# Cross-attention on one core: a new order of the score products, and the place of one wait among them

## The chip, the cores and the metric

The kernel runs on one core of a Trainium2 chip. The metric is the device time of one execution in microseconds, as the median of several runs; lower is better. TensorE (PE in the profile) multiplies matrices into PSUM, VectorE (DVE), ScalarE (ACT) and GpSimd (POOL) work element by element, and SyncE (SP) issues the DMAs. Each engine runs its own list of instructions in order and waits for the others by semaphores.

## What is computed

One cross-attention layer with 8 heads for 8 batches of 256 queries of width 256 and 256 keys of width 192. The mask of the inputs is all ones.

```python
Q = (img_embed @ Wq).reshape(B, -1, H, D).transpose(0, 2, 1, 3)
K = (sent_embed @ Wk).reshape(B, -1, H, D).transpose(0, 2, 1, 3)
V = (sent_embed @ Wv).reshape(B, -1, H, D).transpose(0, 2, 1, 3)
score = jnp.einsum('bhqd,bhkd->bhqk', Q, K) / math.sqrt(D)
score = jnp.where(mask, score, -jnp.inf)
attn = jax.nn.softmax(score, axis=-1)
ctx = jnp.einsum('bhqk,bhkd->bqhd', attn, V).reshape(B, -1, H * D)
out = ctx @ Wo + img_embed
# then a layer norm over the last axis, times gamma, plus beta
```

## The kernel before

The weights are folded once: Wq and Wk of a head into a matrix A (`fold_A`), Wv and Wo into C (`fold_C`, one call for two heads). A score is then x A ctx^T, an output is attn ctx C. To keep float32 accuracy with faster products, each operand is split into a high part (float32r, made by ScalarE's `hi_part`) and a low part (what the high part leaves out, made by a subtraction on VectorE or GpSimd, `lo_part`), and a product is the sum of hi x hi, hi x lo and lo x hi.

The work is cut into 32 steps, numbered t: 8 batches (b) times 4 pairs of heads (j). Steps 0 to 5 are written out, steps 6 to 29 are six passes of a loop of four steps, and steps 30 and 31 with the tail are written out again. TensorE's step t is: `scores(t)`, 20 products into the two banks score_bank[0] and [1], one for each head of the pair; `query_products(t + 1)`, 18 products into gU_bank and gL_bank, the queries times A for the next step; `output_products(t - 4)`, 18 products; in steps 0 to 3 one `fold_C`, its last 8 products on line L368; and `context_products(t - 3)`, 20 products (from step 3 on). A loop step thus has 76 products.

The context has 192 rows: 128 lower ones (names with L) and 64 upper ones (names with U). In `scores`, each of the two halves q of a head's bank (128 queries each) gets five products. Two use the tile gU, which holds the upper rows' high and low part together; two use gL_hi; one uses gL_lo. In these the g tiles are the stationary operand (they are loaded as weights, LDWEIGHTS in the trace) and ctxT_hi or ctxT_lo is the moving one. In steps 0 to 4 the three tiles are parts of g_early, so all bear that name. The names in the trace are `score_bank<-ctxT_hi,gL_lo`: output, moving operand, stationary operand.

Who makes the g tiles of step t + 1, in step t: ScalarE makes the high parts from gU_bank and gL_bank (semaphore g_hi_done, three counts a step). VectorE makes the low parts: two halves of gU (`gU_lo_part`), then gL_lo (`gL_lo_part`), each on line L759, with one count of g_split each. TensorE's scores wait for g_hi_done of 3t + 3 and g_split of 3t + 2 before the first product, and for g_split of 3t + 3, which is the end of gL_lo, before the first product that uses it. After the last product of a head, scores_done goes up, and VectorE forms neg_scores and the row maxima from that head's bank (`maxima`, L813).

VectorE's list in one step, in order: the low part of tL (of step t - 4), maxima of head 0, the sum for tU, the inverse of the row sum, maxima of head 1, the low part of tU, another inverse, the transpose of the first head's probabilities into `squares` (L834; SyncE carries them through memory), in the first step of a batch the centring of the previous batch's output, then `gU_lo_part` twice and `gL_lo_part`, then the transpose of the second head, and at batch ends the residual and statistics. In steps 0 to 3 the low parts of C (`C_lo_part`) come last.

Of the kernel before, what the change touches and what calls it, by code (L numbers as in the profile page):

```python
# [13 lines left out]
P = 128  # L14
# [13 lines left out]
QT = S // P  # L28
# [13 lines left out]
def attention_kernel(nc, xT, x, ctxT, ctx, mask, wqT, wkT, wvT, wo, gamma, beta, out, scratch):  # L42
    es = ExitStack()
    with es:
        def sb(name, shape, dt=F32):
            return es.enter_context(nc.sbuf_tensor(name, shape, dt))

        def bank(name, shape):
            return es.enter_context(nc.psum_tensor(name, shape, F32))

        def sem(name):
            return es.enter_context(nc.semaphore(name))
# [27 lines left out]
        ctxT_hi = sb("ctxT_hi", [P, 2, KV], F32R)  # L80
        ctxT_lo = sb("ctxT_lo", [P, 2, KV], F32R)
# [36 lines left out]
        def g_tiles(t):  # L118

            if isinstance(t, int) and t < EARLY:  # L120
                return tuple(g_early[:, n] for n in range(3))
            return gL_hi[:], gL_lo[:], gU[:]

        score_bank = [bank("score_bank0", [P, QT, KV]), bank("score_bank1", [P, QT, KV])]
# [57 lines left out]
        g_hi_done = sem("g_hi_done")  # L182
        g_split = sem("g_split")
# [140 lines left out]
        def _(pe):  # L324
            def split_products(into, pairs, first=True, last=True, shared=False):

                for n, (stationary, moving) in enumerate(pairs):
                    ins = nc.tensor.matmul(into, stationary, moving, start=first and n == 0,  # L328
                                           stop=last and n == len(pairs) - 1, skip_group_check=shared)
                return ins  # L330
# [60 lines left out]
            def scores(t, j, b, heads=(0, 1)):  # L391

                L_hi, L_lo, U = g_tiles(t)

                if j == 0:

                    pe.wait_ge(ctxT_split, b + 1)
                def products(hh, q, names, first=False):

                    rows = slice(q * P, (q + 1) * P)  # L400
                    hi, lo, up = L_hi[:, hh, rows], L_lo[:, hh, rows], U[:, hh, rows]
                    pairs = {"up": (up, ctxT_hi[:, 1, :]), "up_lo": (up, ctxT_lo[:, 1, :]),
                             "hi": (hi, ctxT_hi[:, 0, :]), "hi_lo": (hi, ctxT_lo[:, 0, :]),
                             "lo": (lo, ctxT_hi[:, 0, :])}
                    return split_products(score_bank[hh][:, q, :], [pairs[name] for name in names],
                                          first=first, last="lo" in names, shared=True)

                pe.wait_ge(g_hi_done, 3 * t + 3)
                pe.wait_ge(g_split, 3 * t + 2)
                for hh in heads:  # L410
                    for q in range(QT):
                        products(hh, q, ["up", "up_lo", "hi", "hi_lo"], first=q == 0)
                    if hh == 0:

                        pe.wait_ge(g_split, 3 * t + 3)
                    for q in range(QT):
                        ins = products(hh, q, ["lo"])
                    ins.then_inc(scores_done, 1)

            def transposes(t):  # L420
# [111 lines left out]
            def step(t, j, b, folds=()):  # L532

                jb, bb = (j - LAG) % PAIRS, b - 1 if j < LAG else b
                ja, ba = (j + 1) % PAIRS, b + 1 if j == PAIRS - 1 else b
                scores(t, j, b)
                query_products(t + 1, ja, ba)
                if not (isinstance(t, int) and t < OUT_LAG):
                    output_products(t - OUT_LAG, j, b - 1)
                for pair in folds:  # L540
                    fold_C(pair)
                if not (isinstance(t, int) and t < LAG):
                    context_products(t - LAG, jb, bb)
# [15 lines left out]
            with pe.Fori(1, B - 1) as b:  # L559
# [3 lines left out]
                step(PAIRS * b + 5, 1, b + 1)  # L563
            step(STEPS - 2, 2, B - 1)
            scores(STEPS - 1, 3, B - 1)

            output_lowers(STEPS - 5, 3, B - 2)
# [591 lines left out]
```

## Time and profile before

| | |
|---|---|
| median of 3 runs | 315.35 us (315.15 to 315.68) |
| profiled execution | 315.15 us |
| its span | 313.3 us |
| TensorE busy | 306.4 us, 98% |
| VectorE busy | 253.2 us, 81% |
| ScalarE busy | 221.7 us, 71% |
| GpSimd busy | 181.5 us, 58% |
| mean granted clock of TensorE | 0.995 of full speed |

The span runs from the first to the last recorded instruction; 1.85 us of the profiled execution lie outside it. TensorE shows as two engines: PE is the products, PEld the loads of their stationary operands. Both overlap: a product's record is longer than the distance to the next one's start, so starts are compared, not durations.

### The profile page before, as it was taken

How to read it: one execution, taken by the hardware profiler on the slowest of the kernel's cores; microseconds unless marked ns; L12 is line 12 of the kernel's file. 1: busy time of each engine (PE TensorE's matmuls, PEld its weight loads, DVE VectorE, ACT ScalarE, POOL GpSimd, SP SyncE). 2: the span in 40 equal slices, each digit the busy share in tenths (PEclk: the TensorE clock that was granted, in tenths of full speed). 3: DMA queues.
4: the chain of work that ended last, by engine and by line, in shares of the span. 5: the costliest groups of instructions: out<-in, count | busy, mean ns of one | idle time of the engine just before them, and what ended most of it. 6: DMA issues, size and time to landing. Idle time of an engine off the chain costs nothing.

```text
span 313.3 us, 8037 instructions
## 1 busy us (share of the span) xinstructions
PE 306.4 (98%) x2574; PEld 299.9 (96%) x2574; DVE 253.2 (81%) x721; ACT 221.7 (71%) x601; POOL 181.5 (58%) x183
## 2 busy tenths in 40 slices
PE   8999999999999999999999999999999999999993
PEld 7998888999999999999999999999999999999992
DVE  0467778778999879988998889988998899985786
ACT  2446677778877887678777797678767887777640
POOL 1123476556864587558864586458755686458212
PEclk9999999999999999999999999999999999999998
DMA  7996444463353653574445555364455446440101
GB/s 256 363 406 240 138 134 152 143 218 122 87 178 124 212 166 118 175 238 147 134 126 184 162 165 154 141 224 134 135 189 160 148 154 184 139 156 9 36 0 67
DMA packets 46911, 50.27 MB, mean 160 GB/s; under 512 B 3504, under 2 KB 37040, under 8 KB 46896
## 3 DMA queue, kind: packets, MB, share of 16 engines
q1 hardware_dynamic: 46608, 49.56, 47.9%
q10 hardware_dynamic: 288, 0.52, 0.7%
q8 instruction: 8, 0.13, 0.2%
q14 instruction: 7, 0.06, 0.1%
HBM read 32.24 MB, written 17.83 MB: 160 GB/s over the span
## 4 chain that ended last, share of the span: by engine, by line
PE 95%; DMA 2%; DVE 1%; SPq 1%; issue 0%; POOLq 0%; POOL 0%
PE score_bank L328 24%; PE out_bank L328 19%; PE gL_bank L328 14%; PE tL_bank L328 14%; PE tU_bank L328 9%; PE gU_bank L328 7%; DMA wq_raw<-in_wqT 2%; PE spare_bank L328 1%; PE spare_bank L362 1%; PE tL_bank L362 1%; PE tL_bank L344 1%; PE tU_bank L344 1%; PE out_bank L368 1%; PE tU_bank L368 1%; PE out_bank L344 0%; PE spare_bank L344 0%
## 5 line engine op out<-in xcount | busy, mean ns | idle before, releaser
L1038 POOL TENSOR_TENSOR probs<-probs,inv_sum 128x512 f32<-128x512 f32 x64 | 66.7, 1043 | 82.2 <-DVE inv_sum L824 81.9
L633 ACT ACTIVATE probs<-neg_scores,neg_max 128x256 f32<-128x256 f32 x128 | 64.1, 502 | 36.9 <-DVE neg_max L813 36.9
L1061 POOL TENSOR_TENSOR pT_lo<-pT_raw,pT_hi 128x512 fp32r<-128x512 f32 x60 | 76.8, 1303 | 8.6 <-ACT pT_hi L589 8.6
L813 DVE CUSTOM_DVE_ANT_0 neg_scores<-score_bank,mask_bias 128x256 f32<-128x256 f32 x128 | 49.1, 420 | 5.5 <-PE score_bank L328 3.0
L834 DVE STREAM_TRANSPOSE squares<-probs 128x512 f32<-128x512 f32 x60 | 42.4, 706 | 2.9 <-DMA scratch<-squares 2.6
L589 ACT ACTIVATE tL_hi<-tL_bank 128x512 fp32r<-128x512 f32 x31 | 18.6, 599 | 26.5 <-PE tL_bank L328 26.4
L328 PE MATMUL gL_bank<-xT_hi,A_hi 128*128 128x256 f32 x128 | 35.3, 276 | 0.0
L328 PE MATMUL gL_bank<-xT_lo,A_hi 128*128 128x256 f32 x128 | 35.3, 276 | 0.0
L328 PE MATMUL gL_bank<-xT_hi,A_lo 128*128 128x256 f32 x128 | 35.3, 276 | 0.0
L589 ACT ACTIVATE pT_hi<-pT_raw 128x512 fp32r<-128x512 f32 x60 | 34.3, 622 | 0.0
L328 PE MATMUL out_bank<-CL_lo,tL_hi 128*128 128x256 f32 x118 | 32.6, 276 | 0.0
L328 PE MATMUL out_bank<-CL_hi,tL_hi 128*128 128x256 f32 x118 | 32.6, 276 | 0.0
L328 PE MATMUL out_bank<-CL_hi,tL_lo 128*128 128x256 f32 x118 | 32.6, 276 | 0.0
L759 DVE TENSOR_TENSOR tL_lo<-tL_bank,tL_hi 128x512 fp32r<-128x512 f32 x31 | 21.4, 689 | 13.5 <-ACT tL_hi L589 13.4
L328 PE MATMUL score_bank<-ctxT_hi,gU 128*128 128x256 f32 x108 | 29.8, 276 | 0.0
L328 PE MATMUL score_bank<-ctxT_lo,gU 128*128 128x256 f32 x108 | 29.8, 276 | 0.0
L328 PE MATMUL score_bank<-ctxT_hi,gL_hi 128*128 128x256 f32 x108 | 29.8, 276 | 0.0
L328 PE MATMUL score_bank<-ctxT_lo,gL_hi 128*128 128x256 f32 x108 | 29.8, 276 | 0.0
L861 DVE TENSOR_TENSOR tU<-tU_bank,tU_moved 64x256 f32<-64x256 f32 x62 | 26.0, 419 | 1.6 <-ACT tU_moved L674 0.6
L328 PE MATMUL tL_bank<-pT_hi,ctxL_hi 128*128 128x256 f32 (+1 forms) x122 | 24.3, 279 | 0.0
L759 DVE TENSOR_TENSOR gU<-gU_bank,gU 64x256 fp32r<-64x256 f32 x54 | 22.8, 422 | 1.8
L328 PE MATMUL tL_bank<-pT_hi,ctxL_lo 128*128 128x256 f32 (+1 forms) x122 | 24.2, 278 | 0.0
(176 smaller groups left out, 997.7 us busy)
## 6 DMA issues: line engine op xcount, KB each, us to landing
scratch<-squares SPq DMA_DIRECT2D x30, 512.0 KB, 3.2
pT_raw<-scratch SPq DMA_DIRECT2D x120, 128.0 KB, 3.1
xT_raw<-in_xT SPq DMA_DIRECT2D x8, 256.0 KB, 4.6
ctxT_raw<-in_ctxT SPq DMA_DIRECT2D x8, 256.0 KB, 4.8
wo_raw<-in_wo SPq DMA_DIRECT2D x4, 512.0 KB, 13.6
x_res<-in_x SPq DMA_DIRECT2D x8, 256.0 KB, 3.2
out<-y SPq DMA_DIRECT2D x7, 256.0 KB, 2.7
wq_raw<-in_wqT SPq DMA_DIRECT2D x3, 512.0 KB, 7.5
```

The source lines that it names most:

```text
L328: ins = nc.tensor.matmul(into, stationary, moving, start=first and n == 0, stop=last and n == len(pairs) - 1, skip_group_check=shared)
L344: ins = nc.tensor.matmul(dst[:, i * DL:(i + 1) * DL], wq_raw[:, h * DT + d, i * P:(i + 1) * P], wk_raw[:, h * DT + d, :], start=d == 0, st ...
L362: ins = nc.tensor.matmul(lower[:, hh, :], wv_raw[:, h * DT + d, 0:P], wo_raw[:, h * DT + d, :], start=d == 0, stop=d == DT - 1)
L368: ins = nc.tensor.matmul(upper[hh * UP:(hh + 1) * UP, 0, :], wv_raw[:, h * DT + d, P:DL], wo_raw[:, h * DT + d, :], start=d == 0, stop=d = ...
L589: return nc.scalar.activation(dst, src, ACT.Copy)
L633: nc.scalar.activation(probs[j % 2][:, n, :], neg_scores[:, n, :], ACT.Exp, bias=neg_max[:, n:n + 1], scale=-1.0, accum_out=row_sum[:, n:n ...
L759: return nc.vector.tensor_tensor(dst, whole, hi.bitcast(F32), ALU.subtract)
L813: nc.vector.tensor_tensor_reduce(out=neg_scores[:, n, :], in0=score_bank[hh][:, q, :], in1=mask_bias[:], scale=-SCALE, scalar=3.0e38, op0= ...
L834: nc.vector.transpose(squares[:, :, rows, :].rearrange("p s n c -> p n s c"), probs[j % 2][:, rows, :].rearrange("p n (s c) -> p n s c", c ...
L861: nc.vector.tensor_tensor(tU[part, :], places("tU", t)[0][part, hh, :], tU_moved[part, :], ALU.add).then_inc(tU_summed, 1)
L1038: nc.gpsimd.tensor_tensor(probs[j % 2][:, rows, :], probs[j % 2][:, rows, :], inv, ALU.mult) \
L1061: nc.gpsimd.tensor_tensor(pT_lo[j % 2][:, k].rearrange("p hh (q i r) -> p (hh q) i r", q=QT, i=ROWS), pT_raw[j % 2][:, k].rearrange("p i n ...
```

## The change

Only the order of the products in `scores` changes, and with it the place of one wait. Before, a head's eight products with gU and gL_hi for both halves q came first, then the two with gL_lo. Now each half gets its five products in a row. The start flag is now set on the first product of each half, not on that of the first half alone. The wait for gL_lo stands ahead of the first product that uses it in both versions; that is the ninth of head 0 before, and the fifth now.

```diff
@@ -395,26 +395,21 @@
                 if j == 0:
 
                     pe.wait_ge(ctxT_split, b + 1)
-                def products(hh, q, names, first=False):
-
-                    rows = slice(q * P, (q + 1) * P)
-                    hi, lo, up = L_hi[:, hh, rows], L_lo[:, hh, rows], U[:, hh, rows]
-                    pairs = {"up": (up, ctxT_hi[:, 1, :]), "up_lo": (up, ctxT_lo[:, 1, :]),
-                             "hi": (hi, ctxT_hi[:, 0, :]), "hi_lo": (hi, ctxT_lo[:, 0, :]),
-                             "lo": (lo, ctxT_hi[:, 0, :])}
-                    return split_products(score_bank[hh][:, q, :], [pairs[name] for name in names],
-                                          first=first, last="lo" in names, shared=True)
-
-                pe.wait_ge(g_hi_done, 3 * t + 3)
-                pe.wait_ge(g_split, 3 * t + 2)
                 for hh in heads:
+                    if hh == 0:
+
+                        pe.wait_ge(g_hi_done, 3 * t + 3)
+                        pe.wait_ge(g_split, 3 * t + 2)
                     for q in range(QT):
-                        products(hh, q, ["up", "up_lo", "hi", "hi_lo"], first=q == 0)
-                    if hh == 0:
-
-                        pe.wait_ge(g_split, 3 * t + 3)
-                    for q in range(QT):
-                        ins = products(hh, q, ["lo"])
+                        rows = slice(q * P, (q + 1) * P)
+                        hi, lo, up = L_hi[:, hh, rows], L_lo[:, hh, rows], U[:, hh, rows]
+                        split_products(score_bank[hh][:, q, :],
+                                       [(up, ctxT_hi[:, 1, :]), (up, ctxT_lo[:, 1, :]),
+                                        (hi, ctxT_hi[:, 0, :]), (hi, ctxT_lo[:, 0, :])], last=False)
+                        if hh == 0 and q == 0:
+
+                            pe.wait_ge(g_split, 3 * t + 3)
+                        ins = split_products(score_bank[hh][:, q, :], [(lo, ctxT_hi[:, 0, :])], first=False)
                     ins.then_inc(scores_done, 1)
 
             def transposes(t):
```

TensorE's list at the scores of step 3, in the part that is written out; all three g tiles are called g_early there. Before:

```order
L328 MATMUL score_bank0<-ctxT_hi,g_early 128x256 [waits g_split,g_hi_done]
L328 MATMUL score_bank0<-ctxT_lo,g_early 128x256
L328 MATMUL score_bank0<-ctxT_hi,g_early 128x256
L328 MATMUL score_bank0<-ctxT_lo,g_early 128x256
L328 MATMUL score_bank0<-ctxT_hi,g_early 128x256
L328 MATMUL score_bank0<-ctxT_lo,g_early 128x256
L328 MATMUL score_bank0<-ctxT_hi,g_early 128x256
L328 MATMUL score_bank0<-ctxT_lo,g_early 128x256
L328 MATMUL score_bank0<-ctxT_hi,g_early 128x256 [waits g_split]
```

The same place on TensorE after the change:

```order
L328 MATMUL score_bank0<-ctxT_hi,g_early 128x256 [waits g_split,g_hi_done]
L328 MATMUL score_bank0<-ctxT_lo,g_early 128x256
L328 MATMUL score_bank0<-ctxT_hi,g_early 128x256
L328 MATMUL score_bank0<-ctxT_lo,g_early 128x256
L328 MATMUL score_bank0<-ctxT_hi,g_early 128x256 [waits g_split]
```

The second wait for g_split has moved from the ninth product to the fifth.

TensorE's list at the scores of the fourth step of the loop, where gU and gL_lo have names of their own. Before:

```order
L409 REGISTER_ALU [waits g_hi_done]
L328 MATMUL score_bank0<-ctxT_hi,gU 128x256 [waits g_split]
L328 MATMUL score_bank0<-ctxT_lo,gU 128x256
L328 MATMUL score_bank0<-ctxT_hi,gL_hi 128x256
L328 MATMUL score_bank0<-ctxT_lo,gL_hi 128x256
L328 MATMUL score_bank0<-ctxT_hi,gU 128x256
L328 MATMUL score_bank0<-ctxT_lo,gU 128x256
L328 MATMUL score_bank0<-ctxT_hi,gL_hi 128x256
L328 MATMUL score_bank0<-ctxT_lo,gL_hi 128x256
L328 MATMUL score_bank0<-ctxT_hi,gL_lo 128x256 [waits g_split]
L328 MATMUL score_bank0<-ctxT_hi,gL_lo 128x256
```

The same place on TensorE after the change:

```order
L402 REGISTER_ALU [waits g_hi_done]
L328 MATMUL score_bank0<-ctxT_hi,gU 128x256 [waits g_split]
L328 MATMUL score_bank0<-ctxT_lo,gU 128x256
L328 MATMUL score_bank0<-ctxT_hi,gL_hi 128x256
L328 MATMUL score_bank0<-ctxT_lo,gL_hi 128x256
L328 MATMUL score_bank0<-ctxT_hi,gL_lo 128x256 [waits g_split]
L328 MATMUL score_bank0<-ctxT_hi,gU 128x256
L328 MATMUL score_bank0<-ctxT_lo,gU 128x256
L328 MATMUL score_bank0<-ctxT_hi,gL_hi 128x256
L328 MATMUL score_bank0<-ctxT_lo,gL_hi 128x256
L328 MATMUL score_bank0<-ctxT_hi,gL_lo 128x256
```

The first gL_lo product, with its wait, now stands ahead of the second half's four products; the register instruction ahead of the scores is the same.

## Rows read from the trace of the kernel before

**Rows 1.** The page: busy times by engine, and the last chain's shares by engine.
```profile
PE 306.4 (98%) x2574; PEld 299.9 (96%) x2574; DVE 253.2 (81%) x721; ACT 221.7 (71%) x601; POOL 181.5 (58%) x183
...
PE 95%; DMA 2%; DVE 1%; SPq 1%; issue 0%; POOLq 0%; POOL 0%
```

**Rows 2.** The chain in order of time, loop: start us, us, engine, tile, count.
```profile
154.71 2.27 PE score_bank L328 x20
...
157.66 1.36 PE gL_bank L328 x12
...
163.33 2.27 PE score_bank L328 x20
```

**Rows 3.** Waits of weight loads: engine, line, releaser, total us, times, longest us.
```profile
PEld score_bank L328 <- issue: 1.3, 3, 0.5
```

**Rows 4.** Timeline, step 3's scores: start us, us, engine, operation, [idle before, releaser].
```profile
39.55 0.71 DVE L834 STREAM_TRANSPOSE squares<-probs 128x512 f32<-128x512 f32 x1 [0.33 <-DMA scratch<-squares]
...
40.13 0.64 PEld L368 LDWEIGHTS tU_bank<-wo_raw,wv_raw 128*64 128x64 f32 x8 [0.33 <-issue]
...
40.29 0.88 DVE L759 TENSOR_TENSOR g_early<-gU_bank,g_early 64x256 fp32r<-64x256 f32 x2
...
41.20 0.69 DVE L759 TENSOR_TENSOR g_early<-gL_bank,g_early 128x512 fp32r<-128x512 f32 x1
41.28 0.19 PEld L328 LDWEIGHTS score_bank<-ctxT_hi,g_early 128*128 128x128 f32 x1 [0.52 <-issue]
...
41.74 0.19 PEld L328 LDWEIGHTS score_bank<-ctxT_hi,g_early 128*128 128x128 f32 x1
...
42.23 0.19 PEld L328 LDWEIGHTS score_bank<-ctxT_hi,g_early 128*128 128x128 f32 x1
```

**Rows 5.** Timeline, steps 1 and 2: gL_lo on VectorE and score weight loads.
```profile
26.17 0.69 DVE L759 TENSOR_TENSOR g_early<-gL_bank,g_early 128x512 fp32r<-128x512 f32 x1
...
26.85 0.19 PEld L328 LDWEIGHTS score_bank<-ctxT_hi,g_early 128*128 128x128 f32 x1
...
33.41 0.69 DVE L759 TENSOR_TENSOR g_early<-gL_bank,g_early 128x512 fp32r<-128x512 f32 x1
...
33.77 0.19 PEld L328 LDWEIGHTS score_bank<-ctxT_hi,g_early 128*128 128x128 f32 x1 [0.39 <-issue]
...
34.23 0.19 PEld L328 LDWEIGHTS score_bank<-ctxT_hi,g_early 128*128 128x128 f32 x1
```

**Rows 6.** Timeline, steps 9, 13, 29: gL_lo on VectorE, fifth score load.
```profile
93.88 0.69 DVE L759 TENSOR_TENSOR gL_lo<-gL_bank,gL_hi 128x512 fp32r<-128x512 f32 x1
...
94.60 0.19 PEld L328 LDWEIGHTS score_bank<-ctxT_hi,gU 128*128 128x128 f32 x1
...
128.26 0.69 DVE L759 TENSOR_TENSOR gL_lo<-gL_bank,gL_hi 128x512 fp32r<-128x512 f32 x1
...
129.05 0.19 PEld L328 LDWEIGHTS score_bank<-ctxT_hi,gU 128*128 128x128 f32 x1
...
266.07 0.69 DVE L759 TENSOR_TENSOR gL_lo<-gL_bank,gL_hi 128x512 fp32r<-128x512 f32 x1
...
266.87 0.19 PEld L328 LDWEIGHTS score_bank<-ctxT_hi,gU 128*128 128x128 f32 x1
```

**Rows 7.** Timeline, step 27: the same two.
```profile
248.50 0.69 DVE L759 TENSOR_TENSOR gL_lo<-gL_bank,gL_hi 128x512 fp32r<-128x512 f32 x1
...
249.64 0.19 PEld L328 LDWEIGHTS score_bank<-ctxT_hi,gU 128*128 128x128 f32 x1
```

**Rows 8.** Timeline, tail: tL_lo on VectorE and the load that waits for it.
```profile
304.95 0.69 DVE L759 TENSOR_TENSOR tL_lo<-tL_bank,tL_hi 128x512 fp32r<-128x512 f32 x1
...
305.70 0.19 PEld L328 LDWEIGHTS spare_bank<-CL_hi,tL_hi 128*128 128x128 f32 x1 [0.23 <-DVE tL_lo L759]
```

**Rows 9.** Timeline, step 15: end of head 0's products and the VectorE work behind.
```profile
146.84 0.39 PE L328 MATMUL score_bank<-ctxT_hi,gL_lo 128*128 128x256 f32 x2
...
147.43 0.43 DVE L813 CUSTOM_DVE_ANT_0 neg_scores<-score_bank,mask_bias 128x256 f32<-128x256 f32 x1 [0.20 <-PE score_bank L328]
```

## The prediction

> **What bounds the kernel now.** I read the page's busy shares and its chain of waits first. TensorE is busy for 306.4 of the 313.3 us, and 95% of the chain that ended last is TensorE work [rows 1]. Other engines' idle time costs nothing unless TensorE waits for them, so two questions decide: does the change alter the time of TensorE's own stream, and does it make TensorE wait where it did not before?
>
> The chain in order of time shows the stream of one loop step. The 20 score products start at 154.71 us and those of the next step at 163.33 us, so a step takes 8.62 us [rows 2]. Score products go out every 2.27 / 20 = 0.1135 us, those into gL_bank every 1.36 / 12 = 0.1133 us. A single record is longer (0.28 us), because products overlap; the distance between starts is what counts. The list of waits of the weight loads has a score_bank row of three unexplained gaps, 1.3 us together [rows 3]; they are the starts of steps 1, 2 and 3. So TensorE never waits for gL_lo now. What I need is by how much it misses waiting. For that I set, step by step, the end of VectorE's subtraction that makes gL_lo (0.69 us in each row) against the start of TensorE's fifth score weight load. Why the fifth: the order of instructions shows that the wait for g_split, which stood on the ninth product, now stands on the fifth. A product's weights are its stationary operand, here gL_lo, so the load is what must wait.
>
> **The change part by part.** *The reordered products.* The same 20 products per step are issued, with the same operands; nothing is added, and head 0 still ends with its tenth product, when scores_done tells VectorE to go on. The old order changed the half of score_bank it writes three times per head, the new one once. The gL_bank products change half once in twelve and are issued at 0.1133 us, the score products at 0.1135 us [rows 2]. The most that fewer changes could give is 20 x 0.0002 us per step, 32 steps, 0.1 us; the rows differ by rounding, so I take 0. The new start flag on the second half's first product goes with an overwrite instead of a first accumulation; I take 0 as well, since gL_bank's two halves both begin with a start flag and keep the 0.1133 us.
>
> *The wait, four products earlier.* Queued behind it on TensorE is everything; who waits for that is VectorE (neg_scores), but in the first steps it has other work until after head 0 is ready. The wait now needs gL_lo four products, 0.45 to 0.48 us, sooner. The margin is the start of the fifth load minus the end of gL_lo:
>
> Step 3: gL_lo ends at 41.20 + 0.69 = 41.89, the fifth load started at 41.74: margin -0.15 us. The ninth started at 42.23, so the old place had 0.34 us to spare [rows 4].
>
> Step 1: 26.17 + 0.69 = 26.86 against 26.85: -0.01 us. Step 2: 33.41 + 0.69 = 34.10 against 34.23: +0.13 us [rows 5].
>
> The loop: the fourth step of each pass (steps 9, 13, 17, 21, 25, 29) is the tight one, as VectorE's work for it comes after centring the previous batch's output. Step 9: 93.88 + 0.69 = 94.57 against 94.60: +0.03 us. Step 13: 128.95 against 129.05: +0.10 us. Step 29: 266.76 against 266.87: +0.11 us. The three between lie at +0.10 or +0.11 [rows 6]. The least margin of any other step is step 27's: 249.19 against 249.64, +0.45 us [rows 7]. Those steps cost nothing; if VectorE were half a microsecond later they would begin to.
>
> To the end of the VectorE record comes a release latency L until TensorE's load starts. Two rows show it. In step 3 the first score load, which waits for gU's second subtraction, starts at 41.28, and that subtraction ends at 40.29 + 0.88 = 41.17: 0.11 us [rows 4]. In the tail tL_lo ends at 304.95 + 0.69 = 305.64 and the load waiting for it starts at 305.70: 0.06 us [rows 8]. I take 0.085 us, their middle. "Advanced Engine Details and Errata" of the Trainium skill, under Network/Comms, has reading a semaphore from a sequencer at 50 to 100 ns; by an estimate from that page the sum below would be 0.22 to 0.32 us, so trace and page agree.
>
> The sum. Step 3: 0.15 + 0.085 = 0.235 us. Step 9: 0.085 - 0.03 = 0.055 us. Steps 13 to 29: 0 (with L = 0.11, 0.01 each or less). Step 2: 0. Step 1: 0.01 + 0.085 = 0.095 us, but I do not add it. Step 2's first score load starts 0.39 us after the L368 loads before it end; step 3's starts 41.28 - (40.13 + 0.64) = 0.51 us after it, since it is held by gU. VectorE's time there does not come from TensorE: its chain goes back to the transpose at 39.55, which waited for the squares' DMA. So TensorE arriving 0.095 us later just uses up those 0.12 us [rows 4, 5]. After step 3 there is no such slack: the loop's steps follow one another without a gap [rows 2], a delay there moves everything behind, and the other engines' work moves with it. Sum: 0.235 + 0.055 = 0.29 us, say 0.3. With L = 0.06 it is 0.24; with L = 0.11 it is 0.26 + 0.08 + 0.05 = 0.39.
>
> This is a cost on a profiled execution of 315.15 us (span 313.3): 315.45 us. That run stands 0.20 us below the median of the three, 315.35 us, and so the forecast as a median is 315.65 us.
>
> **The rivals.** *Nothing shows (315.35 us).* For it: the sum is under 0.1% and smaller than the spread of the three runs, 0.53 us. Should TensorE be released before VectorE's record ends, L is below zero and step 3's 0.15 us is the most that is left. Against it: both rows of L are positive.
>
> *A late release in the loop (316.46 us; the other side).* Loop waits compare with a register, and both rows of L lie outside the loop. The nearest row inside is from the other direction: the last head-0 product ends at 146.84 + 0.39 = 147.23 and VectorE starts at 147.43, L = 0.20 us [rows 9]. That gives step 3 0.35, step 1 0.21 - 0.12 = 0.09, step 9 0.17 and the five others 0.10 each: 1.11 us. Where it decides: from step 3 on the sum is 7L - 0.38, which passes 0.63 us (0.2%) at L = 0.144 us. Against it: that row is of another pair of engines, and a product's end is modelled, so part of the 0.20 us may be no latency. The old order tells nothing here, as its wait was always met 0.34 us or more ahead.
>
> *The wait stops the loads from running ahead (319.0 us).* Each load starts with the product before it. If a wait that was satisfied only recently forced one load to stand alone, a step would lose one spacing of 0.113 us; over 32 steps, 3.6 us. The rule stands in "TensorE: Matmul & The Clock Gate" of the Trainium skill, under Step-by-step: what each phase is for: the queue pulls weight loads ahead of running products, which a wait could cut short. Against it: the old order has the same wait in the same 32 steps, where it costs nothing, and step 3's loads one to five take 0.46 us, five to nine, with the wait at their end, 0.49 [rows 4]. Whatever a met wait costs, it costs before and after alike.
>
> *The order of products is itself faster.* The 0.1 us above is all that the rows allow; to pass 0.2% something outside them would be needed. That the compiler leaves the order as it was is excluded by the instruction order.
>
> **How the numbers follow.** About 0.2%, 0.63 us, is what a measurement of this kernel can tell from no change. The stall of some 0.2 to 0.4 us gets 62%, nothing at all 18%, late release 12%, the lost run-ahead 2%, another mishap that costs 2%, something faster 4%. The first two lie within 0.2%: 80% same, 16% slower, 4% faster. The range: at the low end nothing at all less some of the spread of runs, 315.0 us; at the high end late release with L = 0.20, 316.5 us.
>
> **What would show it.** Right: in the new profile the fifth score load of step 3 starts some 0.24 us later than its rhythm, at 0.06 to 0.11 us after the end of gL_lo; step 9 shows a gap of under 0.1 us; all other loop steps show an unbroken spacing of 0.113 us and the same 8.61 or 8.62 us; step 3's first load stays near 41.28 us. Wrong: gaps in steps 13 to 29 of 0.1 us each (late release), a gap in every step (lost run-ahead), a score spacing other than 0.1135 us, or step 3's start moved along with step 1's stall.

## The result, and the profile after

The changed kernel takes 323.22 us (median of 4 runs, 323.14 to 323.62); the kernel before, on the same chip, 315.51 us (315.15 to 315.77). That is a ratio of 1.0248, with an interval of 1.0230 to 1.0266: 7.7 us slower, and outside the predicted range of 315.0 to 316.5 us. The profiled execution took 323.15 us, with a span of 321.3 us. Some kernels below have two groups of times about 8 us apart at no lower granted clock, and for those every run is listed.

The page of the kernel after: busy times, and the last chain by engine, which answer to [rows 1].

```profile
PE 314.5 (98%) x2574; PEld 308.1 (96%) x2574; DVE 253.1 (79%) x721; ACT 221.9 (69%) x601; POOL 181.1 (56%) x183
...
PE 95%; DMA 2%; DVE 1%; SPq 1%; POOLq 0%; issue 0%; POOL 0%
```

The 2,574 products are the same, and TensorE's busy time has grown by 8.1 us. Its share of the span is 98% as before. The other engines' busy times are the same within 0.4 us. So TensorE does not wait longer, it works longer, and a busy share cannot show that. The list of waits says the same; of the kernel after, the weight loads' row for score_bank that answers to [rows 3] (total us, times, longest us):

```profile
PEld score_bank L328 <- issue: 1.2, 3, 0.4
```

What did grow is the distance between the starts of products. The chain of the kernel after in order of time (start us, us, what), which answers to [rows 2]:

```profile
157.37 2.36 PE score_bank L328 x20
...
160.44 1.41 PE gL_bank L328 x12
...
166.32 2.36 PE score_bank L328 x20
```

Score products now go out every 2.36 / 20 = 0.118 us and gL_bank products every 1.41 / 12 = 0.118 us; before it was 0.1135 and 0.1133. The gL_bank products were not touched by the change at all. A step takes 8.95 us instead of 8.62.

To see where this begins, I counted products in stretches of TensorE's work without other gaps. The windows of the kernel before (stretch, its us, busy us with the products that overlap the stretch, granted clock of TensorE as a share of full speed, DMA share, GB/s):

```profile
54.00:94.00 40.00, 40.00 (x355) 1.00 0.46 150
95.00:135.00 40.00, 40.00 (x355) 1.00 0.50 159
...
250.00:290.00 40.00, 40.00 (x356) 1.00 0.41 129
```

The same windows of the kernel after:

```profile
54.00:94.00 40.00, 40.00 (x356) 1.00 0.47 149
95.00:135.00 40.00, 40.00 (x342) 1.00 0.46 155
...
250.00:290.00 40.00, 40.00 (x342) 1.00 0.43 137
```

Up to 94 us the two are equal. Behind it the kernel after has 342 products in 40 us where the kernel before has 355 (two or three of each count were already running at the stretch's start, so 40 us divided by the count is up to 1% below the spacing). The granted clock is 1.00, the higher of its two levels (2.4 GHz), in all of them. The DMA share is lower in one slow window and higher in the other (0.46 for 0.50, 0.43 for 0.41), so it does not go with the spacing. Only one thing lies between the windows: step 9, the tight step of [rows 6]. The timeline of the kernel after there (start us, us, engine, line, operation):

```profile
94.17 0.69 DVE L754 TENSOR_TENSOR gL_lo<-gL_bank,gL_hi 128x512 fp32r<-128x512 f32 x1
...
94.65 0.28 PE L328 MATMUL score_bank<-ctxT_lo,gU 128*128 128x256 f32 x1
...
94.77 0.19 PEld L328 LDWEIGHTS score_bank<-ctxT_lo,gL_hi 128*128 128x128 f32 x1
...
94.88 0.28 PE L328 MATMUL score_bank<-ctxT_lo,gL_hi 128*128 128x256 f32 x1
94.91 0.19 PEld L328 LDWEIGHTS score_bank<-ctxT_hi,gL_lo 128*128 128x128 f32 x1
95.00 0.30 PE L328 MATMUL score_bank<-ctxT_hi,gL_lo 128*128 128x256 f32 x1
...
95.14 0.28 PE L328 MATMUL score_bank<-ctxT_hi,gU 128*128 128x256 f32 x1
...
95.26 0.28 PE L328 MATMUL score_bank<-ctxT_lo,gU 128*128 128x256 f32 x1
```

gL_lo ends at 94.17 + 0.69 = 94.86 us and the fifth load starts at 94.91; the loads ahead of it start with products, at 94.77 and 94.88, and this one is 0.03 us late. That is the stall predicted for step 9, at about half its predicted length. Ahead of it products start 0.11 us apart, behind it 0.12, and so it stays. By the unrounded starts it is 113.3 ns for 363 products and 117.8 ns for the following 1,724. 1,724 x 4.5 ns = 7.8 us: this is the whole loss. Before, 113.3 ns held for 2,089 products, from 53.46 to 290.3 us.

The kernel before has all of these rhythms too. Its chain in order of time:

```profile
19.07 2.60 PE score_bank L328 x20
...
51.23 2.39 PE score_bank L328 x20
...
54.30 1.36 PE gL_bank L328 x12
...
298.13 2.36 PE score_bank L328 x20
...
302.14 1.41 PE tL_bank L328 x12
```

The scores of step 4, whose weights lie in g_early, go at 2.39 / 20 = 0.120 us; the loop behind them at 0.1133; the tail, behind other interruptions, at 0.118. So the theory was: TensorE's stream has several lasting rhythms, and an interruption, however short, can change it for another.

### The profile page after: what moved, and what is told of

It is laid out like the page before. It is cut to its first block, busy times and chain, and to the rows that moved or that the text cites. A ratio compares the mean times of both kernels' runs of the same rounds, so it can differ in the third digit from the quotient of the medians.

```text
span 321.3 us, 8037 instructions
## 1 busy us (share of the span) xinstructions
PE 314.5 (98%) x2574; PEld 308.1 (96%) x2574; DVE 253.1 (79%) x721; ACT 221.9 (69%) x601; POOL 181.1 (56%) x183
## 4 chain that ended last, share of the span: by engine, by line
PE 95%; DMA 2%; DVE 1%; SPq 1%; POOLq 0%; issue 0%; POOL 0%
PE score_bank L328 24%; PE out_bank L328 19%; PE gL_bank L328 14%; PE tL_bank L328 14%; PE tU_bank L328 9%; PE gU_bank L328 7%; DMA wq_raw<-in_wqT 2%; PE spare_bank L328 1%; PE spare_bank L362 1%; PE tL_bank L362 1%; PE tL_bank L344 1%; PE tU_bank L344 1%; PE out_bank L368 1%; PE tU_bank L368 1%; PE out_bank L344 0%; PE spare_bank L344 0%
## 5 line engine op out<-in xcount | busy, mean ns | idle before, releaser
L328 PE MATMUL score_bank<-ctxT_hi,gL_lo 128*128 128x256 f32 x108 | 30.1, 279 | 0.0
```

## The experiments

**1. Take the stall away.** From the kernel after; VectorE makes gU's second part and gL_lo ahead of centring:

```diff
-                if ends is not None and j == 0:
-                    centre(ends)
                 gU_lo_part(t + 1, 0)
                 gU_lo_part(t + 1, 1)
                 gL_lo_part(t + 1)
+                if ends is not None and j == 0:
+                    centre(ends)
```

> The new order of products, but VectorE makes gU and gL_lo ahead of centring the previous output in the tight step (9, 13, ...), which gives gL_lo over 1 us of margin there. In the trace of the new order TensorE's starts are 113.3 ns apart up to step 9, where the fifth load waits 0.03 us, and 117.8 ns apart in everything after. Theory A (a short stall throws TensorE's stream into a slower rhythm that then lasts): no stall in the loop, 113.3 ns up to the transposes of the tail, 315.5 to 316.0 us. Theory B (the new order itself, with its start flags, is slow once something starts it): about 323 us.

Measured: 324.50 us, 1.0293 (1.0276 to 1.0310); my theory's value missed. The stall for gL_lo is gone, but the edit made another: centring now delays tU_lo. Waits, a timeline row of the first of them, and windows of this kernel:

```profile
PEld out_bank L328 <- DVE tU_lo L754: 2.7, 6, 1.1
```

```profile
101.00 0.19 PEld L328 LDWEIGHTS out_bank<-CU_hi,tU_hi 128*128 128x128 f32 x1 [1.09 <-DVE tU_lo L754]
```

```profile
54.00:99.00 45.00, 45.00 (x399) 1.00 0.46 148
102.00:136.00 34.00, 34.00 (x291) 1.00 0.47 156
...
210.00:243.00 33.00, 33.00 (x294) 1.00 0.49 162
```

The first window covers step 9 and keeps 45 / 399 = 0.113 us, where the kernel after had lost it. Behind the first wait it is 34 / 291 = 0.117, and behind the fourth 33 / 294 = 0.112. By the unrounded starts, products go 117.8 ns apart behind five of the six waits and 113.3 ns apart behind the fourth. So a wait can also lead back to 113.3 ns. This run alone does not exclude theory B, as all its slow stretches have the new order; experiment 2 does.

**2. The old order with the early wait**, from the kernel before:

```diff
                         products(hh, q, ["up", "up_lo", "hi", "hi_lo"], first=q == 0)
-                    if hh == 0:
-                        pe.wait_ge(g_split, 3 * t + 3)
+                        if hh == 0 and q == 0:
+                            pe.wait_ge(g_split, 3 * t + 3)
```

> The old order of products, with only the wait for gL_lo moved up to the fifth product, which does not need it. Theory A: the stall at step 9 comes back and with it 117.8 ns for the rest, 323 us. Theory B: the old order keeps 113.3 ns, 315.5 to 315.9 us.

Measured: 323.1, 322.99, 322.96 and once 315.19 us. Order and start flags are those of before, so theory B cannot explain the loss. The slow rhythm begins again at step 9, from a stall of 0.02 us (timeline of this kernel); the chain's gL_bank row of step 16 shows it lasting:

```profile
94.13 0.69 DVE L759 TENSOR_TENSOR gL_lo<-gL_bank,gL_hi 128x512 fp32r<-128x512 f32 x1
...
94.87 0.18 PEld L328 LDWEIGHTS score_bank<-ctxT_hi,gU 128*128 128x128 f32 x1
```

```profile
160.39 1.41 PE gL_bank L328 x12
```

The run at 315.19 us has the same instructions and no loss. Its trace was not taken, so whether it had the stall is not known. It probably did: in the five traces where no wait stands on the fifth product of step 9 and its spacing is 113.3 ns (before, 3, 4, 7 and 12), the fifth load starts 0.02 to 0.04 us after the end of gL_lo, and a held load needed 0.05 us.

**3 and 4. One stall alone**, from the kernel before, in step 5 and in step 30:

```diff
                 for hh in heads:
+                    if hh == 1 and isinstance(t, int) and t == 5:
+                        pe.wait_ge(max_done, 4 * t + 1)
```

> The old kernel with a single added stall of some 0.8 us: in step 5 TensorE waits ahead of head 1 for VectorE's first maximum of head 0. Theory A: 0.8 us for the stall, and some 2,000 products behind it 4.5 ns slower each, 9 us: about 325 us. Theory B, or a rhythm that comes back by itself: 316.3 us. If only very short stalls do it, also 316.3 us.

> The same single stall in step 30 instead of step 5. Theory A: 0.8 us and only the 110 or so products up to the transposes, where the slow rhythm began anyway, 0.5 us: about 316.8 us, 8 to 9 us less than with the stall in step 5. Theory B: 316.3 us, the same as with the stall in step 5.

Measured, step 5: 316.6, 316.96, 325.0 and 325.62 us. Step 30: 317.08 us (316.13 to 317.53), 1.0051 (1.0034 to 1.0068). The profiled run of step 5 is that of 316.6 us; its timeline shows the wait, its windows the rhythm ahead of it and behind it:

```profile
62.28 0.19 PEld L328 LDWEIGHTS score_bank<-ctxT_hi,gU 128*128 128x128 f32 x1 [0.87 <-DVE neg_max L816]
```

```profile
54.00:61.00 7.00, 7.00 (x65) 1.00 0.48 134
63.00:103.00 40.00, 40.00 (x356) 1.00 0.44 143
```

Here the 113.3 ns came back. By its times, the same stall in the same kernel costs either little more than itself or some 8 to 9 us on top; from 62.3 us to the loop's end there are 228 us / 0.1133 = 2,012 products, and 4.5 ns for each is 9.1 us. With hardly any products behind it (step 30), no run pays that, while the expectations of 316.3 and 316.8 us lie too close together for those runs to decide between them. That the two long runs went at 117.8 ns is inferred from their time; their traces were not taken.

The traces of the kernel after and of experiments 1 to 4 and 8 show eleven stalls in steps 5 to 30 (six of them in experiment 1). By the unrounded starts, eight (0.02 to 1.09 us long) are followed by 117.8 ns and three (0.15, 0.87 and 0.87 us) by 113.3 ns. So a stall gives the slow rhythm often, not always, and a longer one not more surely.

**5, 9 and 10. Where the operands lie.** Why do the early scores go at 120 ns? The tensors allocated behind eps_col and power_col (8 bytes per partition each) lie 16 bytes off those ahead of them: g_early, ctxT, xT and CL against gL, gU, A and tL. In experiment 5 both columns are allocated after rstd, in 9 only power_col is (8 bytes off), in 10 a gap of 16 bytes is added (32 off):

```diff
         eps_col = sb("eps_col", [P, QT])
         power_col = sb("power_col", [P, QT])
+        gap = sb("gap", [P, 4])
```

> The old kernel with the two 8-byte columns eps_col and power_col stored elsewhere, so that g_early and the tiles behind it no longer lie 16 bytes off. In all traces so far the score products of steps 0 to 4, whose weights are g_early, start 120 ns apart, and what follows them starts 113.3 ns apart, each time. If it is the 16 bytes that make the 120 ns, and the 120 ns that lead to 113.3 ns behind, then steps 0 to 4 show 113.3 or 117.8 ns, and the loop takes the rhythm that the last stall before it happens to leave: runs of about 315 us or of about 324 us, either. If the 120 ns have another cause, nothing changes: 315.3 us in every run.

> The old kernel with only eps_col ahead of g_early and the tiles behind it, so they lie 8 bytes off instead of 16. What the runs so far show: products whose weights and moving operand lie alike (both 16 off, or both 0 off) start 120 ns apart; where one lies 16 bytes off the other, 113.3 or 117.8 ns. If only alike or not alike matters, this kernel takes 315.3 us, as at 16 bytes. If the 16 bytes are a unit of the memory, 8 bytes count as alike and every product takes 120 ns: 329.8 us.

> The old kernel with 16 bytes more ahead of g_early, so that it and the tiles behind it lie 32 bytes off. If the places repeat every 32 bytes, this is the same as no offset at all: 120 ns for every product and 329.8 us. If they don't: 113.3 ns in the loop and 315.3 us.

Measured: 329.81 us, 1.0456 (1.0439 to 1.0474) with no offset; 322.68 us, 1.0231 (1.0212 to 1.0250) with 8 bytes; 329.70 us, 1.0454 (1.0435 to 1.0473) with 32. The last two are of two runs each. The expectation of 5 had neither the value nor the reason, the measured time of 9 fell between its two values, and 10 came in at the first of its two. Chains of the three in that order, gL_bank in a loop step:

```profile
164.41 1.44 PE gL_bank L326 x12
```

```profile
161.69 1.40 PE gL_bank L326 x12
```

```profile
164.22 1.44 PE gL_bank L329 x12
```

With 0 or 32 bytes every product of the loop takes 1.44 / 12 = 0.120 us, with 8 about 0.117, with 16 (the kernel before) 0.1133. What counts is the position of the weights against that of the moving operand, and 32 bytes are the same as none; other distances were not tried. Early scores take 120 ns because g_early and ctxT both lie behind the two columns.

"TensorE: Matmul & The Clock Gate" of the Trainium skill, under Step-by-step: what each phase is for, says that "Loading the next tile's weights doesn't steal SBUF read bandwidth from the running matmul." These runs do not fit that well: the same loads and products take 6% longer by the place of their operands alone, and here the measurement decides. That the load and the moving operand hinder each other as they are read would explain it, but no run shows where the time goes.

**6 and 11. The new order with some products alike.** If a row of alike products leads into 113.3 ns, the new order must lose little but the scores' own 120 ns once these are alike, stall or not. From the kernel after; in 11 only gU moves, in 6 gL_hi and gL_lo as well:

```diff
-        gU = sb("gU", [P, 2, S], F32R)
...
         power_col = sb("power_col", [P, QT])
+        gU = sb("gU", [P, 2, S], F32R)
```

> The new order, with gL_hi, gL_lo and gU stored behind the two small columns, 16 bytes off, like g_early. If the 20 score products of a step then start 120 ns apart and lead back to 113.3 ns, the stall at step 9 no longer lasts: the other 56 products of a step start 113.3 ns apart, the scores cost 20 x 6.7 ns x 27 = 3.6 us, and every run takes about 319 us, less than the 323 us of the new order although nothing in it does less. If the slow rhythm stays, or the offset means nothing: 323 us or more.

> The new order with gU alone stored 16 bytes off, like ctxT_hi and ctxT_lo, so that 8 of a step's 20 score products have weights and moving operand alike, in pairs. If a pair is enough to lead the stream back to 113.3 ns, the stall at step 9 costs one step at most and the pairs 8 x 6.7 ns x 27 = 1.4 us: 317.0 us in every run. If it takes a longer row of them: 323 us or a little more.

Measured: 319.03 us, 1.0116 (1.0099 to 1.0133), and 316.82 us, 1.0044 (1.0029 to 1.0060); both were expected. Chains of 6 and of 11, one loop step each:

```profile
165.24 2.40 PE score_bank L328 x20
...
168.32 1.36 PE gL_bank L328 x12
```

```profile
164.52 2.32 PE score_bank L328 x20
...
167.52 1.36 PE gL_bank L328 x12
```

Only the scores pay, 0.120 or 0.116 us each, and everything behind them goes at 0.1133. In 11 the layout wins back 6.4 of the 7.7 us with the changed order kept. But the values were right for less than the reason: neither trace has a stall in the loop. Slower scores leave VectorE more time; step 9 of 6, in the timeline, has a margin of 95.47 - (94.53 + 0.69) = 0.25 us:

```profile
94.53 0.69 DVE L754 TENSOR_TENSOR gL_lo<-gL_bank,gL_hi 128x512 fp32r<-128x512 f32 x1
...
95.47 0.19 PEld L328 LDWEIGHTS score_bank<-ctxT_hi,gL_lo 128*128 128x128 f32 x1
```

So 6 and 11 do not test whether alike products mend a stall in the loop. Step 1 of the kernel after has such a case: its scores are alike, one of them was held, and the queries behind them go at 1.36 / 12 = 0.1133 us (its chain in order of time):

```profile
26.86 2.61 PE score_bank L328 x20
...
30.15 1.36 PE gL_bank L328 x12
```

By the unrounded starts this holds in steps 0 to 4 of all ten traces with g_early at this place (before, after, 1 to 4, 6 to 8 and 11): behind the alike scores the query products go 113.2 to 113.4 ns apart, in every one of the 50 steps.

**7 and 8. Half of the change.** From the kernel after, with the old code of the scores in some steps only: in 7 where j == 1 (the tight steps), in 8 in all others.

```diff
+                if j == 1:
+                    ...
+                    return
                 for hh in heads:
```

> The new order in all steps but those with j = 1 (1, 5, 9, 13, ..., 29), which keep the old one. Theory A (the stall of 0.03 us at step 9 is the cause): no stall in the loop, 315.3 to 315.7 us in every run. Theory B (the new order of the products or their start flags): two thirds or more of the loss stays, about 321 us.

> The opposite: the new order in the steps with j = 1 alone. Theory A: the whole loss, 323 us, with a run near 315.3 us where the stall happens not to occur or to leave the rhythm as it was. Theory B: a quarter of the loss, 317.3 us.

Measured, 7: 315.43 us (10 runs), 1.0002 (0.9992 to 1.0012). 8: 323.09, 323.29, 323.3 and once 315.18 us. Theory A forecast both. A loop step's gL_bank in the chains of 7 and of 8, and windows of 8:

```profile
166.14 1.36 PE gL_bank L328 x12
```

```profile
160.40 1.41 PE gL_bank L328 x12
```

```profile
54.00:94.00 40.00, 40.00 (x355) 1.00 0.47 151
250.00:286.00 36.00, 36.00 (x308) 1.00 0.42 138
```

With the new order in 24 of 32 steps, and no stall in the loop, nothing is lost. With it in the eight j == 1 steps alone, all of it is in three runs of four, and in its trace the rhythm again turns at the fifth score product of step 9, at 95.1 us by the unrounded starts.

**12. A faster kernel?** From the kernel before: g_early only in step 4, and the tL halves of two steps near the end put where they are alike with CL, to lead the tail back to 113.3 ns.

```diff
-            if isinstance(t, int) and t < EARLY:
+            if isinstance(t, int) and t == EARLY - 1:
...
+            if name == "tL" and isinstance(t, int) and STEPS - 4 <= t < STEPS - 2:
+                return tL_bank, xT_hi[:], xT_lo[:]
```

> The old kernel with two changes of tiles. g_early, alike with ctxT, is used in step 4 alone, so that the scores of steps 0 to 3 go out 113.3 or 117.8 ns apart instead of 120 (80 x 2.2 to 6.7 ns, 0.2 to 0.5 us less), while step 4 still leads into 113.3 ns ahead of the loop. And tL of steps 28 and 29 is stored in xT_hi and xT_lo, alike with CL, so that in the tail the 12 products that use them lead back to 113.3 ns: 26 products each time 4.5 ns less, 0.2 us. Together 0.4 to 0.7 us less than before, 314.8 us. If the early steps and the tail have slack that takes this up, 315.4 us; if the loop is then entered at 117.8 ns, 324 us.

Measured: 315.37 us (11 runs, one of them 322.39), 0.9998 (0.9988 to 1.0007): no gain, and not the 314.8 us expected. Its chain:

```profile
26.79 2.56 PE score_bank L330 x20
...
30.05 1.41 PE gL_bank L330 x12
...
293.12 0.91 PE tL_bank L330 x8
```

The early scores, no longer alike, take 2.56 instead of 2.59 us, but the queries behind them now take 1.41 / 12 = 0.1175 us instead of 1.36 / 12. What the scores save, the 18 query products behind them lose again. It is the other half of the reading of step 1 above: with alike scores ahead the queries go at 0.1133, without them at 0.1175. The tail did go faster (0.91 / 8 = 0.114 us), and then waited longer for tL_lo (0.35 us, before 0.23). No version here beats the kernel before.

## Why the prediction was wrong

**The reordered products at nothing: right.** Experiment 2 loses as much with the old order, and experiment 7 nothing with the new one in 24 steps.

**The stall at step 9: it came, at about half its size.** The latency is 94.91 - 94.86 = 0.05 us, nearer the lower of the two rows from which I took 0.085, and the stall 0.03 us (predicted 0.055). Step 1, from the timeline of the kernel after:

```profile
26.54 0.69 DVE L754 TENSOR_TENSOR g_early<-gL_bank,g_early 128x512 fp32r<-128x512 f32 x1
...
27.29 0.30 PEld L328 LDWEIGHTS score_bank<-ctxT_hi,g_early 128*128 128x128 f32 x2
```

27.29 - (26.54 + 0.69) = 0.06 us latency, and a stall of some 0.04 us, where 0.095 was predicted. "Advanced Engine Details and Errata" of the Trainium skill, under Network/Comms, puts a sequencer's semaphore read at 50 to 100 ns; both rows agree.

**Step 3, the largest term (0.235 us): missed in this execution.** Same view:

```profile
41.18 0.69 DVE L754 TENSOR_TENSOR g_early<-gL_bank,g_early 128x512 fp32r<-128x512 f32 x1
...
41.57 0.19 PEld L328 LDWEIGHTS score_bank<-ctxT_hi,g_early 128*128 128x128 f32 x1 [0.39 <-issue]
...
42.03 0.31 PEld L328 LDWEIGHTS score_bank<-ctxT_hi,g_early 128*128 128x128 f32 x2
```

TensorE came 0.29 us later than in [rows 4] (41.57 for 41.28), while gL_lo ended at 41.87 as before; the fifth load had no stall. The prologue's margins vary between executions by as much as the term: with the old order in step 3, gL_lo ended 0.14 us after the start of the fifth load in the traces of experiments 4 and 8, and 0.13 us ahead of it in that of 3. In the trace of experiment 1, with the new order, the fifth load of step 3 was held for some 0.08 us.

**Steps 13 to 29 at nothing: right** as stalls. But each of their products cost 4.5 ns more.

**The step that failed** is the sentence that after step 3 "a delay there moves everything behind, and the other engines' work moves with it". It takes a stall to cost its own length and the 0.1133 us between products as a constant of the kernel. The runs show instead that a stall can change the spacing of all products behind it: the 0.03 us at step 9 turned 113.3 into 117.8 ns and cost 7.8 us. Of the chances, only the 2% for another mishap had a cost of this size, and it named no mechanism. The evidence was in the trace of before. Equal products took 2.39 us at 51.23, 2.27 us in the loop and 2.36 us in the tail at 298.13, and I read only the loop's rows. Had I asked why, the cost of a stall at step 9 would have had a second value, 1,724 x 4.5 ns, beside 0.055 us.

**The rivals.** Nothing shows: the stall did come. Late release in the loop: a latency of 0.05 us, not 0.20. Lost run-ahead was nearer in size and wrong in mechanism: I looked for a lost spacing in each step with a wait, and experiment 7 and steps 5 to 8 of experiment 2 show that a wait that is met costs nothing; it is the first one that is not met which changes all the following. That the size came nearer is luck. My argument against it, that met waits cost nothing before, was true and beside the point. One sign that I had named, a score spacing other than 0.1135 us, is the one that appeared.

**Open.** Which part of the chip holds the rhythm; what decides between 113.3 and 117.8 ns behind a stall (the same program gave both groups of times in experiments 2, 3, 8 and, once in 11 runs, 12, of which only one trace each was taken); and why the products behind alike ones go at 113.3 ns, which steps 0 to 4 and experiment 12 show but do not explain.

## What to carry to other kernels

Divide a row of products in the chain by its count in several parts of the span before taking the spacing as given; where equal products differ, find what lies ahead of each change. A wait put ahead of a product in a stream without gaps is surely free only if it is always met: otherwise its price can be not its length but the spacing of everything behind it, so leave it the margin of the releaser's worst step, or keep it where it was. Look at where weights and moving operand lie relative to each other: here 16 bytes apart was the best of the four distances tried, and the same program with no distance 4.6% slower.

## What the hardware showed that was not expected

- Products of 256 columns with a weight load each go at 113.3, about 117.8 or 120 ns, for up to 2,089 products in a row, at a granted clock of 1.00 throughout.
- 0.02 to 0.03 us of waiting can cost 7.8 us, 2.5% of the kernel. Of the 4 + 4 runs of experiments 2 and 8, two had no such loss.
- The position of weights against moving operand, 0, 8, 16 and 32 bytes apart, gives 329.8, 322.7, 315.5 and 329.7 us for the old order's instructions.
- Products with both operands alike cost 120 ns; the unlike ones right behind them went at 113.3 ns in steps 0 to 4, even in step 1 with its stall, and at 117.5 ns when the products ahead were no longer alike.
